# Three tiles' weighted expert sums moved from VectorE to float32 diagonal products on TensorE

### What does this kernel compute?

```python
gate_in = jnp.concatenate([full_agg, hp_agg, wp_agg], axis=-1)      # means over time
gate_logits = (gate_in @ gate_w + gate_b) * (1.0 + scale) + shift
gate_scores = jax.nn.softmax(gate_logits, axis=-1)
topk_w, topk_i = jax.lax.top_k(gate_scores, 2)                      # made to sum to 1
w_be = jnp.sum(topk_w[..., None] * onehot, axis=1)
for e in range(4):
    h = jax.nn.gelu(context_c @ ew1[e] + eb1[e], approximate=True)
    y = h @ ew2[e] + eb2[e]
    out = out + w_be[:, e][:, None, None] * mask[e][None, :, None] * y
shared = jax.nn.gelu(context_c @ sw1 + sb1, approximate=True) @ sw2 + sb2
return x + out + shared
```

### Which lines change?

For tiles 12, 13 and 14 TensorE makes the sum over the experts: ScalarE writes four 128x128 diagonal matrices with the weights (scaled from I64, which is 64 times the identity; the three tiles have the same weights, and no expert is masked in them), TensorE multiplies each with the expert's rows in float32 and adds the four in a PSUM bank (two banks in turn), and VectorE adds the bank to the row once. The three sums stand in TensorE's program at steps T + 7, T + 10 and T + 13, between the up and the down products. The gate scores' products stand ahead of step T + 1's up products, where they stood behind them. VectorE's list of work has nine entries in place of eight (six pairs and three single tiles, before it seven pairs and one single tile), spread over the same steps.

```diff
+        SUMMED = range(N_TILES - 4, N_TILES - 1)
+        diag = stage[:, 1, UNIT - E * P:].rearrange("p (e n) -> p e n", e=E)
+        sum_bank = lambda n: bank[(2, 7)[n % 2]][:, 0:D]
...
+            def weighted_sum(n):
+
+                i = SUMMED[n]
+                if n == 0:
+                    pe.wait_ge(diag_ready, E)
+                    pe.wait_ge(y_ready, max(q for j, q, m in NETS if j in SUMMED) + 1)
+                after(pe, out_ready, SUMMED[n - 2] + 1 if n >= 2 else 0)
+                for m in range(1, E + 1):
+                    last = nc.tensor.matmul(sum_bank(n), diag[:, m - 1, :], routed_rows(i * TS, m), start=m == 1, stop=m == E)
+                last.then_inc(sum_psum, 1)
+
+            SUM_STEPS = {T + 7: 0, T + 10: 1, T + 13: 2}
             for t in range(T, LAST_UP + 3):
                 if t == T + ROUTED:
                     token_weights()
-                step3_up(t)
                 if t == T + 1:
                     gate_scores()
+                step3_up(t)
+                if t in SUM_STEPS:
+                    weighted_sum(SUM_STEPS[t])
                 step3_down(t)
...
                 step3(t)
                 hidden_high(t)
+                if t == T + 4:
+                    act.wait_ge(wtok_ready, 1)
+                    for e in range(E):
+                        nc.scalar.activation(diag[:, e, :], I64[:, :], ACT.Identity, scale=wtok[:, SUMMED[0], e:e + 1])\
+                            .then_inc(diag_ready, 1)
...
-            pairs = [(i, i + 1) for i in range(0, N_TILES - 2, 2)] + [(N_TILES - 2,)]
+            pairs = [(i, i + 1) for i in range(0, SUMMED[0], 2)] + [(i,) for i in SUMMED]
+
+            def add_summed(i):
+
+                n = i - SUMMED[0]
+                dve.wait_ge(sum_psum, n + 1)
+                nc.vector.scalar_tensor_tensor(halves(routed_rows(i * TS, E)), halves(sum_bank(n)), UNSCALE,
+                                               X[:, :, i * TC:(i + 1) * TC], ALU.mult, ALU.add).then_inc(out_ready, 1)
+
             steps_left = range(T + 3, LAST_UP + 4)
             for n, t in enumerate(steps_left):
                 tail_blocks(t)
                 places = len(steps_left) - 2
                 for pair in pairs[n * len(pairs) // places:(n + 1) * len(pairs) // places] if n < places else ():
                     finished_in(pair)
-                    add_routed(pair)
+                    if pair[0] in SUMMED:
+                        add_summed(pair[0])
+                    else:
+                        add_routed(pair)
```

More of the change, by code:

```diff
@@ L223, in build @@
             "mx_ready", "ex_ready", "sel_ready", "wsel_psum", "w_ready", "y_ready", "out_ready"))
+        diag_ready, sum_psum = sem("diag_ready"), sem("sum_psum")
         block = ctx.enter_context(nc.Block())
+        SUMMED = range(N_TILES - 4, N_TILES - 1)
+        diag = stage[:, 1, UNIT - E * P:].rearrange("p (e n) -> p e n", e=E)
+        sum_bank = lambda n: bank[(2, 7)[n % 2]][:, 0:D]
         flat = lambda t: t.rearrange("p a n -> p (a n)")
```

### What did one profiled run look like?

How to read it: one execution, slowest core, us unless ns; L and a number is a source line. 1 busy time by engine, 2 the same in 40 slices (tenths; PEclk the granted TensorE clock), 3 DMA queues, 4 the chain that set the end, 5 groups by cost and what they waited for, 6 DMA issues and landing times.

```text
span 1171.1 us, 70396 instructions
## 1 busy us (share of the span) xinstructions
PE 1123.8 (96%) x30286; PEld 1065.7 (91%) x30286; DVE 1011.1 (86%) x5846; ACT 604.5 (52%) x2836; POOL 0.2 (0%) x4
## 2 busy tenths in 40 slices
PE   7999999999999999998479999999999999999996
PEld 7999999999999999997479999999999999999996
DVE  6899999999999999999978888887888887877778
ACT  3444444444444444444346666665666665656574
POOL 0000000000000000000000000000000000000000
PEclk8999999999999999998569999999999999999999
DMA  5111011101101110110000000000000000000002
GB/s 200 31 32 30 19 32 31 30 20 32 32 21 29 31 32 19 31 27 26 2 2 4 3 3 4 3 3 3 3 3 3 3 3 3 3 3 3 3 4 72
DMA packets 10504, 24.71 MB, mean 21 GB/s; under 512 B 1992, under 2 KB 4688, under 8 KB 10192
## 3 DMA queue, kind: packets, MB, share of 16 engines
q1 hardware_dynamic: 9760, 20.14, 5.9%
q10 hardware_dynamic: 432, 0.08, 0.0%
HBM read 18.12 MB, written 2.10 MB: 17 GB/s over the span
## 4 chain that ended last, share of the span: by engine, by line
PE 91%; DVE 7%; issue 1%; ACT 1%; DMA 0%; ACTq 0%; DVEq 0%
PE bank L334 38%; PE bank L547 15%; PE bank L556 15%; PE bank L306 9%; PE bank L516 7%; PE bank L510 6%; DVE X L1285 1%; PE bank L411 1%; DVE X L1066 1%; DVE early L1146 0%; DVE pre L1061 0%; PE bank L402 0%; DVE rows_last L1285 0%; DMA pre<-in_ident 0%; DVE stage L1118 0%
## 5 line engine op out<-in xcount | busy, mean ns | idle before, releaser
L556 PE MATMUL bank<-Sh,early 128*128 128x256 f16 x1136 | 230.4, 273 | 4.9 <-DVE early L1146 4.9
L547 PE MATMUL bank<-early,Sh 128*128 128x128 f16 x2272 | 233.6, 220 | 0.5 <-DVE early L1088 0.5
L334 PE MATMUL bank<-h_parts,early 128*128 128x32 f16 x6120 | 217.9, 177 | 1.6 <-issue 0.9
L547 PE MATMUL bank<-early,Sl 128*128 128x128 f16 x1136 | 204.6, 220 | 0.0
L334 PEld LDWEIGHTS bank<-h_parts,early 128*128 128x128 f16 x6120 | 187.1, 96 | 10.2 <-issue 2.4
L334 PE MATMUL bank<-kept_parts,early 128*128 128x32 f16 x6096 | 189.5, 175 | 0.4 <-issue 0.3
L547 PEld LDWEIGHTS bank<-early,Sh 128*128 128x128 f16 x2272 | 183.3, 98 | 1.0 <-DVE early L1088 0.7
L758 ACT ACTIVATE early<-bank,eb1s 128x128 f32<-128x128 f32 x568 | 170.7, 356 | 16.9 <-PE bank L547 13.0
L334 PEld LDWEIGHTS bank<-kept_parts,early 128*128 128x128 f16 x6096 | 171.3, 96 | 0.5 <-issue 0.3
L510 PE MATMUL bank<-h_parts,Sl 128*128 128x8 f16 x3072 | 151.1, 167 | 18.6 <-DVE h_parts L1125 18.6
L556 PE MATMUL bank<-Sl,early 128*128 128x256 f16 x568 | 154.8, 273 | 0.0
(11 more groups left out here) (147 smaller groups left out, 2310.7 us busy)
## 6 DMA issues: line engine op xcount, KB each, us to landing
stage<-in_split SPq DMA_DIRECT2D x32, 384.0 KB, 3.3
out<-rows_last SPq DMA_DIRECT2D x16, 128.0 KB, 2.3
X<-in_xT SPq DMA_DIRECT2D x3, 512.0 KB, 11.1
pre<-in_c SPq DMA_DIRECT2D x1, 768.0 KB, 4.5
pre<-in_w SPq DMA_DIRECT2D x1, 768.0 KB, 6.6
pre<-in_u SPq DMA_DIRECT2D x1, 768.0 KB, 7.9
early<-in_eb SPq DMA_DIRECT2D x1, 640.0 KB, 4.1
X<-in_xT SPq DMA_DIRECT2D x1, 384.0 KB, 8.8
```

The lines of the kernel that those rows point to most:

```text
L334: last = nc.tensor.matmul(psum[:, 0:copies, m, :], w[:, gate, k, m * P:(m + 1) * P], h[:, None, :].broadcast_to([P, copies, B]), start=Fal ...
L547: last = nc.tensor.matmul(out_, w[:, m, cols], x[:, h, k, :], start=k == 0 and n == 0, stop=k == K - 1 and n == 2)
L556: last = nc.tensor.matmul(acc, part[:, t % 3, j, :], w[:, m, f * D:(f + 1) * D], start=f == 0 and n == 0, stop=False, skip_group_check=True)
```

### How fast was the old version?

| what | before |
|---|---|
| median of 3 runs | 1175.39 us (1172.64 to 1175.65) |
| the profiled execution's own time | 1172.91 us |
| its span in the trace | 1171.1 us |
| TensorE busy | 1123.8 us, 96% |
| VectorE busy | 1011.1 us, 86% |
| ScalarE busy | 604.5 us, 52% |
| mean granted TensorE clock | 0.972 |

### What happened to the run time?

Change in run time: +0.4%.

| what | before | after |
|---|---|---|
| median of 13 runs each, taken together | 1174.33 us (1172.64 to 1177.36) | 1179.46 us (1177.16 to 1183.43) |
| ratio after to before, 95% interval | | 1.004 (1.003 to 1.005) |
| the profiled execution's own time | 1172.91 us | 1177.16 us |
| its span | 1171.1 us | 1175.4 us |
| TensorE busy | 1123.8 us | 1130.2 us |

The kernel became slower, by some 5 us, though VectorE is busy for 4 us less. The stages ahead of the tail also differ a little from one run to the next, so the tails are compared by a clock of their own: from the start of step T's 18 up products to the end of VectorE's last operation. Before that is 1128.60 to 1168.43, 39.83 us; after it is 1127.40 to 1172.67, 45.27 us: 5.44 us more. The steps ahead of the tail took 1.20 us less in this trace, so the loss is in the tail.

What follows compares the result with a forecast made beforehand. The prediction took the tail's end to hang on TensorE's late restart after tile 12: 1160.3 + 10.8 = 1171.1 against 1168.43, 2.7 us later. It forecast 1178.0 us, range 1175.0 to 1180.8.

Steps and rivals of the forecast that it cites:

- Where the end is set: In the tail, VectorE, nearly always busy from 1136.10 to 1168.43, sets the end; TensorE waits 3.29 us for it.
- The wait: On TensorE, the third sum waits for VectorE to finish tile 12, whose bank it reuses, until about 1160.3.
- The case named against the forecast: VectorE gets to tile 12 by 1158, as the pairs stand earlier in its list; end near 1168.5, time 1175.4 us.
- VectorE's relief: VectorE loses twelve weighted additions and gets back three; nine at 0.40 us are worth 3.6 us, lost at the end.
- The scores' products: Placed ahead of 12 up products (0.67 us), they bring the token weights some 0.6 us sooner.
- The float32 sum: On TensorE, a sum of four float32 products takes 0.9 to 1.8 us, at two to four float16 passes each; 1.6 taken.
- The sum that follows the wait: From tile 12 to the end, 10.8 us: down blocks 4.9, up blocks 2.7, float32 sum 1.6, gelu and split 0.7, VectorE 0.9.
- The single likeliest case: For the whole kernel's time: a change within 0.3%, chance 0.55.

### Why was the prediction right, and what it had too small?

The main cause of the slowdown is one wait. The third of the three sums reuses the first one's PSUM bank, so TensorE, which works in order, has to stand until VectorE has added tile 12, and tile 12 stands in VectorE's list behind all six pairs of tiles. TensorE was idle for 4.04 us at that point, and the up and down products of the last steps, most of which it had done by then in the kernel before, came after it. With a third bank, and so no wait, but all twelve float32 products in place, the ratio to the kernel before went from 1.004 to 0.9996; with only such a wait added to the kernel before it was 1.0053.

Point by point:

- **Where the end is set.** Said: VectorE is nearly always busy to the end before, TensorE waits 3.29 us for it (so its weight loads; its products waited 3.01 us), and the change turns this round. It did: after the change VectorE stands idle for 6.89 us behind tile 12's addition, waiting for what TensorE had been kept from.
- **The wait.** Said: the third sum can only start when tile 12 is added, at 31.7 us after the start of step T's up products (1160.3 less 1128.60). Measured 32.26 us (1159.66 less 1127.40), 0.6 us later. Two things were not in the sum: the addition itself, 0.42 us, and VectorE's waits for ScalarE ahead of it, which had been named without a size. The two longest are 0.84 and 0.77 us, where they were 0.67 and 0.21 before; the second comes from ScalarE's four diagonal matrices (1.26 us), which stand ahead of a gelu. The 0.57 us by which the token weights came sooner go off again. The case named against the forecast, that VectorE gets to tile 12 some 2 us sooner because the pairs stand earlier in its list, held for the pairs alone: they were over 30.14 us after the start of step T's up products, before 31.74. But 1.7 us of other work (splits, finished rows, an addition) that had stood between the pairs now stood between them and tile 12.
- **VectorE's relief.** Said: nine additions fewer are 3.6 us that do not reach the end. They did not: even without the wait the tail was only 0.49 us shorter than before, and the scores' products moved alone gave 0.34 us of that, or 0.58 us where the clock took none of it.
- **The scores' products.** Said: 0.6 us sooner. Moved alone, they brought the token weights 0.57 us sooner and the end 0.34 us: TensorE's last nine down products ran at a granted clock of 0.50 and took 2.11 us in place of 1.16, and VectorE waited 0.24 us for them.
- **The float32 sum.** Said: 1.6 us, out of 0.9 to 1.8. At full clock a sum takes 1.78 us back to back, as the upper end of that has it, at four float16 passes for each product (16 passes, 0.111 us each, against 0.11 us for a float16 down product). The Trainium skill, "FP8 and Floating Point Precision", section "TensorE Precision Notes", says that a true float32 product is made in four passes; by that rule the trace agrees.
- **The sum that follows the wait.** Said: 10.8 us from tile 12 to VectorE's end. Measured 13.01 us (1172.67 less 1159.66). This is the term that was sized too small, and what it lacked was mostly the clock. TensorE began again at 1159.71 at a granted clock of 1.00, which fell to 0.50 from about 1160.6 to 1164; the third sum took 2.91 us, the six down products behind it 1.28 us where they take 0.66. With the idle time filled by 34 needless products, and the wait ending as late, the clock stayed at 1.00, the tail was 1.67 us shorter, and from tile 12 to the end it was 11.34 us. The other 0.5 us is the sum for the most part, 1.99 us behind the wait against the 1.6 said. The Trainium skill, "TensorE: Matmul & The Clock Gate", section "HAM oscillation — how this bites in real kernels", tells of gaps in TensorE's work after which its next products run at half clock. The traces agree that such gaps do it, but a gap's length did not settle it here: behind one of 3.01 us the products ran at 1.00 in the kernel before and at 0.50 in the kernel with the scores' products moved alone.

The tail grew by 5.44 us. By one trace of each kernel it divides so: 4.26 us for the wait at full clock (43.60 with the idle time filled, 39.34 without the wait), 1.67 us for the clock (45.27 less 43.60), and 0.49 us back for all the rest (39.83 less 39.34). Predicted were 2.7 us more. The forecast of 1178.0 us was near the measured 1179.46 us, and the time lay in its range, with two reservations. The single likeliest case that it named, no change within 0.3%, had 0.55, and the measured ratio of 1.004 (1.003 to 1.005) falls on the slower side, which had 0.37. And its base was the median of three runs, 1175.39 us, where thirteen gave 1174.33; against its own base it forecast 2.6 us, about half of the 5.1 us that the runs show. That the forecast came within 1.5 us is in part luck: the base 1.1 us too high made up for some of the change, which was sized 2.5 us too small.

What stays open: how far the kernel would gain with a third bank. Its ratio of 0.9996 (0.9986 to 1.0005) cannot be told from 1. With the sums cut to a quarter the ratio was 0.9991 (0.9978 to 1.0004), no clearer; only the traces tell the two apart, by 0.87 us of tail. An order of VectorE's list with tile 12 ahead of the last pairs was not tried.

### What carries over to other kernels?

Work moved to an engine with slack brings its waits along: an engine that works in order and runs ahead loses its whole lead at one wait for the engine behind it, so ask of each new wait when its event comes, not only how long the new work is. A buffer used in turn is such a wait; a free PSUM bank took this one away at no cost. And relief of the busiest engine counts only as far as it lies ahead of what the other engines wait for: here nine additions of 0.40 us fewer, at the end of its list, and the scores moved besides brought the end forward by less than half a microsecond once the wait was gone.

### What did the runs show of the hardware?

The granted clock did not fall at a fixed point of an idle time. In the changed kernel TensorE was idle for 4.04 us up to 1159.71; the clock was 1.00 all that time and 0.50 only from about 1160.6 to 1164, with TensorE at work, which cost 1.67 us by the kernel with the idle time filled. In the kernel with the wait alone it was idle for 5.83 us up to 1157.14, and the clock fell while it was still idle (1.00 from 1153.00 to 1153.50, 0.76 from 1153.50 to 1154.00, 0.50 from there on); it was still 0.50 from 1158 to 1160 and 0.71 from 1160 to 1161, with TensorE at work again.

An idle time of 3.01 us, alike in two kernels and ahead of the same nine down products, went both ways: they took 1.16 us at 1.00 in the kernel before, and 2.11 us at 0.50 in the one with the scores' products moved alone. The length of an idle time is thus no sure sign of what the next products will cost: the granted clock of the stretch has to be read.
